# Attention written out tile by tile, PE's order by single heads, and one reciprocal for all sums of a tile

### Which function is being tuned?

```python
def step(state, inp):
    At, ut = inp
    new = jnp.einsum('bhij,bhj->bhi', At, state) + ut
    return (new, new)

h = _rmsnorm(x, norm_w)                                  # x: 8 x 512 x 256
v = (h @ W_v.T).reshape(B, T, H, M)                      # H = M = 16
gates = softmax((h @ W_a.T).reshape(B, T, H, M, M + 1))  # over the last axis
a0, A = gates[..., 0], gates[..., 1:]
_, ys = jax.lax.scan(step, zeros(B, H, M), (A over time, a0 * v over time))
return x + ys @ W_out.T
...
x = x + 0.5 * ffn(layernorm(x))
x = x + attention(layernorm(x))
x = x + 0.5 * ffn(layernorm(x))
```

### What was edited?

The loop is gone: all 36 rounds are written out, with constants in the waits. PE makes the logits of a pair head by head and signals each head; it first turns the maxima of the pair two back, makes one head, subtracts those maxima, and makes the other head. Where another small product shares the buffer, it comes first, and the subtraction precedes both heads. ScalarE's order follows. VectorE waits for one head's logits, not for the pair's. The 16 reciprocals of 16 sums in each tile become one operation on 16 x 16 values, at the tile's first step.

```diff
 
         def iterations(eng, body):
 
-            for it in range(LAG_A):
-                body(it, it // 2, it % 2, turn_of(it))
-            with eng.Fori(0, (TILES - 2 * LAG_A) // 6) as q:
-                for u in range(LAG_A, LAG_A + 6):
-                    body(6 * q + u, 3 * q + u // 2, u % 2, turn_of(u))
-            for it in range(TILES - LAG_A, TILES + LAG_A):
-                body(it, it // 2, it % 2, turn_of(it))
-
-        def turn_of(it):
-
-            return PAIRS_OF_HEADS * it % 3
+            for it in range(TILES + LAG_A):
+                body(it, it // 2, it % 2)
+
+        def slot(it, j):
+
+            return (PAIRS_OF_HEADS * it + j) % 3
+
+        def last_user(j):
+
+            return (0, j - 3) if j >= 3 else (1, j - 3 + PAIRS_OF_HEADS)
 
...
             def slot_free(it, j):
 
-                if not (early(it, 1) and j < 3):
-                    pe.wait_ge(ex_ok, PAIRS_OF_HEADS * it + j - 2)
-                if j == 2 and on(it, LAG_A):
-                    pe.wait_ge(ot_full, it - LAG_A + 1)
-                if j == 4:
-                    pe.wait_ge(v_sb, it + 1)
-                if j == 5 and ahead(it):
-                    pe.wait_ge(ht_full, it + 2)
-                if j == 7 and on(it, LAG_A):
-                    pe.wait_ge(o_sb, it - LAG_A + 1)
-
-            def logits(par, j, r):
-                for s in range(2):
-                    h = 2 * j + s
-                    last = product(lp[r][:, s, 0:GATE], ht[par], [x[:, :, h * GATE:(h + 1) * GATE] for x in wa])
-                last.then_inc(l_ps, 1)
+                back, i = last_user(j)
+                if early(it, back):
+                    return
+                pe.wait_ge(ex_ok, PAIRS_OF_HEADS * (it - back) + i + 1)
+                if i == 1:
+                    pe.wait_ge(v_sb, it - back + 1)
+                if i == 2 and ahead(it - back):
+                    pe.wait_ge(ht_full, it - back + 2)
+                if i == 4 and on(it - back, LAG_A):
+                    pe.wait_ge(o_sb, it - back - LAG_A + 1)
+                if i == 7 and on(it - back, LAG_O):
+                    pe.wait_ge(ot_full, it - back - LAG_O + 1)
+
+            def logits(par, j, s, r):
+                h = 2 * j + s
+                product(lp[r][:, s, 0:GATE], ht[par], [x[:, :, h * GATE:(h + 1) * GATE] for x in wa]).then_inc(l_ps, 1)
 
...
+            def beside_product(it, j, par, r):
+
+                if j == 1 and on(it, 0):
+                    values(par, r)
+                elif j == 2 and on(it, 0) and ahead(it):
+                    h_transpose(it + 1, 1 - par, r)
+                elif j == 4 and on(it, LAG_A):
+                    out_product(it, r)
+                elif j == 7 and on(it, LAG_O):
+                    out_transpose(it, r)
+                else:
+                    return False
+                return True
+
+            def body(it, q, par):
                 for j in range(PAIRS_OF_HEADS):
+                    r = slot(it, j)
+                    i = (j - 2) % PAIRS_OF_HEADS
+                    of = it - 1 if j < 2 else it
+                    subtracting = 0 <= of < TILES
+                    if subtracting:
+                        turn_maxima(of, i, slot(of, i))
                     if on(it, 0):
                         slot_free(it, j)
                     elif j == 4:
                         pe.wait_ge(ex_ok, PAIRS_OF_HEADS * TILES)
+                        pe.wait_ge(ot_full, it - LAG_A + 1)
                     elif j == 7 and on(it, LAG_O):
                         pe.wait_ge(o_sb, it - LAG_A + 1)
                     if j == 0 and on(it, 0):
                         pe.wait_ge(ht_lo, it + 1)
-                    r = (rot + j) % 3
-                    if j == 1 and on(it, 0):
-                        values(par, r)
-                    if j == 2 and on(it, 0) and ahead(it):
-                        h_transpose(it + 1, 1 - par, r)
-                    if j == 4 and on(it, LAG_A):
-                        out_product(it, r)
-                    if j == 7 and on(it, LAG_O):
-                        out_transpose(it, r)
-                    if on(it, 0):
-                        logits(par, j, r)
-                    if j == 0 and on(it, 1):
-                        subtract(it - 1, PAIRS_OF_HEADS - 1, (rot + 2) % 3)
-                    if on(it, 0):
-                        if j >= 2:
-                            subtract(it, j - 2, (r + 1) % 3)
-                        if j >= 1:
-                            turn_maxima(it, j - 1, (r + 2) % 3)
-                if on(it, 0):
-                    subtract(it, PAIRS_OF_HEADS - 2, (rot + PAIRS_OF_HEADS - 2) % 3)
-                    turn_maxima(it, PAIRS_OF_HEADS - 1, (rot + PAIRS_OF_HEADS - 1) % 3)
+                    if beside_product(it, j, par, r):
+                        if subtracting:
+                            subtract(of, i, slot(of, i))
+                        if on(it, 0):
+                            logits(par, j, 0, r)
+                            logits(par, j, 1, r)
+                    else:
+                        if on(it, 0):
+                            logits(par, j, 0, r)
+                        if subtracting:
+                            subtract(of, i, slot(of, i))
+                        if on(it, 0):
+                            logits(par, j, 1, r)
 
...
-            def body(it, q, par, rot):
-                if on(it, 1):
-                    exponential(it - 1, 1 - par, PAIRS_OF_HEADS - 1, q - (1 if par == 0 else 0), (rot + 2) % 3)
-                if on(it, LAG_A):
-                    out_columns(it - LAG_A, (rot + 2) % 3)
+            def body(it, q, par):
                 for j in range(PAIRS_OF_HEADS):
-                    r = (rot + j - 2) % 3
-                    if on(it, 0):
-                        if j >= 2:
-                            exponential(it, par, j - 2, q, r)
-                        if j >= 1:
-                            copy_maxima(it, j - 1, (r + 1) % 3)
-                        if j == 3:
-                            values(it, par, r)
-                        if j == 4 and ahead(it):
-                            h_columns(it + 1, 1 - par, r)
-                        if j == 5 and (not isinstance(it, int) or it + 2 < TILES):
-                            h_row(it + 2, par)
-                            x_self(it + 2)
+                    i = (j - 2) % PAIRS_OF_HEADS
+                    r = slot(it - 1 if j < 2 else it, i)
+                    if j < 2 and on(it, 1):
+                        copy_maxima(it - 1, i, r)
+                        exponential(it - 1, 1 - par, i, q - (1 if par == 0 else 0), r)
+                    if j == 1 and on(it, LAG_A):
+                        out_columns(it - LAG_A, r)
+                    if j >= 2 and on(it, 0):
+                        copy_maxima(it, i, r)
+                        exponential(it, par, i, q, r)
+                    if j == 3 and on(it, 0):
+                        values(it, par, r)
+                    if j == 4 and on(it, 0) and ahead(it):
+                        h_columns(it + 1, 1 - par, r)
+                    if j == 5 and (not isinstance(it, int) or it + 2 < TILES):
+                        h_row(it + 2, par)
+                        x_self(it + 2)
                     if j == 6 and on(it, LAG_A):
                         output(it - LAG_A, r)
-                if on(it, 0):
-                    exponential(it, par, PAIRS_OF_HEADS - 2, q, (rot + PAIRS_OF_HEADS - 2) % 3)
-                    copy_maxima(it, PAIRS_OF_HEADS - 1, (rot + PAIRS_OF_HEADS - 1) % 3)
 
...
-            def maximum(it, h, rot):
+            def maximum(it, par, h):
                 j = h // 2
-                r = (rot + j) % 3
-                if h % 2 == 0:
-                    dve.wait_ge(l_ps, PAIRS_OF_HEADS * it + j + 1)
+                r = slot(it, j)
+                dve.wait_ge(l_ps, HEADS * it + h + 1)
...
-            def invert(k, kpar, t):
-                sums = step_g[kpar][:, t, GATE:ROW]
+            def invert(k, kpar):
+                sums = step_g[kpar][:, :, GATE:ROW]
                 dve.reciprocal(sums, sums).then_inc(inv_ok, 1)
 
-            def body(it, q, par, rot):
+            def body(it, q, par):
                 scan = on(it, LAG_S)
                 k = it - LAG_S
                 sg = step_g[par]
 
                 def other_work(place):
                     if place == 0 and scan:
-                        invert(k, par, 0)
+                        invert(k, par)
                     if place == 0 and on(it, LAG_S + 1):
                         keep(k - 1)
-                    if place % 3 == 1 and scan and place // 3 + 1 < STEPS:
-                        invert(k, par, place // 3 + 1)
                     if place % 3 == 2 and on(it, 0):
-                        maximum(it, place // 3, rot)
+                        maximum(it, par, place // 3)
...
                     other_work(3 * t + 1)
                     if scan:
```

(31 more changed lines are left out.)

### Where does the old version spend its time?

How to read it: one execution, slowest core, us unless ns; L and a number is a source line. 1 busy time by engine, 2 the same in 40 slices (tenths; PEclk the granted TensorE clock), 3 DMA queues, 4 the chain that set the end, 5 groups by cost and what they waited for, 6 DMA issues and landing times. The chain is left out here.

```text
span 2103.5 us, 46275 instructions
## 1 busy us (share of the span) xinstructions
PE 1618.4 (77%) x14384; PEld 1295.0 (62%) x14385; DVE 1453.0 (69%) x4222; ACT 822.6 (39%) x1554; POOL 915.6 (44%) x1293
## 2 busy tenths in 40 slices
PE   2675999999972777767767767777258899999983
PEld 2564899999951454544544535545156799999972
DVE  6574555445486499979979979999957655455474
ACT  4553544444431333323333333333152344444431
POOL 1266322222074666656656656666201622222065
PEclk9987999999975999999999999999559999999997
DMA  9400223322252688777777777888524022212135
GB/s 205 166 1 24 73 90 99 100 90 95 78 170 68 160 216 208 191 184 198 198 184 192 204 179 191 210 207 210 118 68 198 26 61 65 65 60 65 46 96 150
DMA packets 214638, 273.89 MB, mean 130 GB/s; under 512 B 78672, under 2 KB 194128, under 8 KB 210128
## 3 DMA queue, kind: packets, MB, share of 16 engines
q1 hardware_dynamic: 200720, 234.65, 41.8%
q0 software_dynamic: 13760, 37.26, 6.5%
HBM read 149.70 MB, written 122.16 MB: 129 GB/s over the span
## 5 line engine op out<-in xcount | busy, mean ns | idle before, releaser
L458 PE MATMUL psum<-work,expert_weights 128*128 128x256 f16 x5280 | 634.7, 279 | 34.0 <-DVE work L872 27.7
L458 PEld LDWEIGHTS psum<-work,expert_weights 128*128 (+1 forms) x5280 | 526.0, 100 | 109.8 <-issue 18.5
L1195 PE MATMUL psum<-gate_weights,work 128*128 128x272 f16 (+1 forms) x3840 | 457.0, 273 | 139.1 <-ACT expert_weights L1330 58.0
L1195 PEld LDWEIGHTS psum<-gate_weights,work 128*128 128x128 f16 x3840 | 338.0, 100 | 218.7 <-ACT expert_weights L1330 121.2
L986 POOL DMA_INDIRECT work<-token_rows,tokens_of_slots x156 | 147.7, 947 | 467.3 <-PE psum L383 440.2
L870 DVE SCALAR_TENSOR_TENSOR work<-work,psum 128x512 f32<-128x512 f32 x220 | 151.1, 687 | 289.1 <-ACT work L651 288.8
L1330 ACT ACTIVATE expert_weights<-psum 128x544 f32<-128x544 f32 x256 | 159.8, 624 | 463.6 <-PE psum L1228 463.6
L473 PE MATMUL psum<-expert_weights,work 128*128 (+1 forms) x2640 | 326.6, 274 | 6.5 <-DVE work L878 6.5
L473 PEld LDWEIGHTS psum<-expert_weights,work 128*128 128x128 f16 x2640 | 254.6, 98 | 36.2 <-issue 5.9
L878 DVE TENSOR_TENSOR work<-work 128x512 f16<-128x512 f32 x220 | 159.2, 724 | 165.7 <-ACT work L658 165.7
L658 ACT ACTIVATE work<-work 128x512 f16<-128x512 f32 x220 | 138.5, 630 | 337.8 <-DVE work L872 337.6
(11 more groups left out here) (153 smaller groups left out, 1445.4 us busy)
## 6 DMA issues: line engine op xcount, KB each, us to landing
gates<-expert_weights SPq DMA_DIRECT2D x128, 576.0 KB, 5.1
expert_weights<-gates SPq DMA_DIRECT2D x128, 576.0 KB, 7.4
slot_outputs<-gate_weights SPq DMA_DIRECT2D x78, 256.0 KB, 2.1
expert_weights<-in_w SPq DMA_DIRECT2D x18, 512.0 KB, 10.9
split_weights<-expert_weights SPq DMA_DIRECT2D x18, 512.0 KB, 2.8
expert_weights<-split_weights SPq DMA_DIRECT2D x1, 9216.0 KB, 37.5
token_rows<-gate_weights SPq DMA_DIRECT2D x2, 4096.0 KB, 14.8
expert_weights<-in_W_a SPq DMA_DIRECT2D x17, 256.0 KB, 4.3
```

The source lines that it names most:

```text
L458: last = pe.matmul(ps[:, h, c * ITEM:(c + 1) * ITEM], g.wf[:, bass.ds(wbase + off, P)], xt[par][:, lx, k], start=(i == 0), stop=(i == 5))
L1195: last = pe.matmul(out, left[:, l, k], right[r][:, k], start=(i == 0), stop=(i == 5))
```

### What were the times without the change?

| what | value |
|---|---|
| time, median of 3 | 2108.07 us (2106.67 to 2108.54) |
| profiled execution | 2105.3 us, span 2103.5 us |
| PE busy | 1618.4 us (77%) |
| VectorE (DVE) busy | 1453.0 us (69%) |
| ScalarE (ACT) busy | 822.6 us (39%) |
| GpSimd (POOL) busy | 915.6 us (44%) |
| transposes of L1244, of two tiles one after the other | start at 1199.91 and 1224.16 us |

### Faster or slower?

Change in run time: -2.6%.

The changed kernel takes 2053.46 us (2052.57 to 2054.30), where the kernel before took 2107.37 us beside it: ratio 0.9744, 95% interval 0.9727 to 0.9761, or 54 us less. The forecast was 2047 us, range 2022 to 2074.

The account below looks back on a forecast made before the run. The prediction took VectorE to bound the attention stage. It summed 27 us for the loop's returns, 26 us for the reciprocals and 8 us for PE's order to 61 us less, about 2047 us, range 2022 to 2074.

Parts of the forecast that it names:

- the loop's returns: At the loop's three returns VectorE's busy time falls; each costs some 9 us, so writing the loop out saves 27 us.
- the reciprocals: In VectorE's steps, 0.07 to 0.09 us of each is on the path; one of 0.4 us instead saves 26 us.
- PE's order: Subtraction between two heads lets the exponential run under the second, sparing VectorE's small stalls: 0.2 to 0.3 us a tile, 8 us.
- VectorE bounds the stage: In the attention stage VectorE is the bound, busy 11.58 of 12 us undisturbed, against PE's 7.83 and less for ScalarE.
- The way to a slower end: PE, awaiting both maxima of the pair two back, lets VectorE run dry 2.5 us a tile: 2135 us; slower 0.04.

### Why was the prediction right in its time and wrong in its terms?

**The main cause.** Two parts of the change gain and one loses. With the loop written out alone the kernel took 2062.51 us against 2108.12 us, 45.6 us less. With the new order of PE and ScalarE besides (16 small reciprocals, VectorE waiting for pairs) it took 2007.35 us, another 55.2 us less; the signal for each head then changes nothing that can be told apart (2006.25 us). Making the 16 reciprocals one gives 47.2 us back: 2053.46 us. So -45.6 - 55.2 - 1.1 + 47.2 = -54.7 us, against 54 us measured beside other runs of the kernel before; the four follow one another, so they add up by themselves, and in another order each would have another size. The forecast of 61 us less was 27 us for the loop's returns, 26 us for the reciprocals and 8 us for PE's order. That the sum came close was luck: 19 us too little for the loop and 48 us too little for the order stood against 73 us too much for the reciprocals.

**The returns of the loop: right, but not all of the loop.** The prediction gave three returns 9 us each. The kernel before shows what a return is; idle time in brackets stands before an instruction, with what ended it:

```profile
1231.28 0.42 DVE L1541 TENSOR_TENSOR expert_weights<-expert_weights,psum 128x256 f32<-128x256 f32 x1 [3.14 <-issue]
...
1236.41 2.40 PEld L1195 LDWEIGHTS psum<-gate_weights,work 128*128 128x128 f16 x12 [8.12 <-issue]
...
1239.36 0.44 DVE L1487 TENSOR_REDUCE work<-psum 128x16 bf16<-128x272 f32 x1 [4.82 <-PE psum L1195]
```

PE stands for 8.12 us with nothing that the profile shows to wait for, VectorE for 3.14 us, and then VectorE waits 4.82 us for PE. The Trainium skill, Runtime: NRT & Kernel Launch, "Instruction fetch mechanics", says that a taken branch out of the window being prefetched forces a fetch before execution can go on, and that straight code is streamed; the trace agrees in that the written-out tiles show no such hole. That the holes are such fetches, no run here shows. But the gain was 45.6 us and not 27: away from the returns a tile of the loop took 24.64 us, a written-out one 23.85 us. The step that failed is the term's size: it compared stretches of the loop with each other, and never a tile of the loop with a written-out one. The kernel before had some: behind its loop three tiles took 23.64 to 23.85 us, which the prediction took for the same steady pace.

**The reciprocals: wrong in both halves.** The prediction put 0.07 to 0.09 us of each small reciprocal on the path, and the large one at 0.4 us, from a sum over 272 values that takes 0.45 us. In straight code the small one costs nothing: a step takes 1.36 us with it and without it. The large one takes 1.74 us, and 1.66 us pass from its start to that of the next operation (1190.30 to 1191.96 in the changed kernel). 240 values more cost 1.74 - 0.24 = 1.50 us, 6.25 ns a value, while a multiply of 256 values takes 0.41 us in all. So a tile takes 23.60 us instead of 22.11 us: 1.49 x 32 = 48 us, measured 47.2. The Trainium skill, VectorE: DVE Perf Modes, "First, the fixed hardware budget", says that a reciprocal runs as an iterative divide with a repeat count of 8; the trace agrees in direction, with 6.25 ns a value against the multiply's 0.41 us for 256.

The small one was not on the path in the loop of the kernel before either. The last step of a tile there has no reciprocal between its sum (L1546) and its scaling (L1551):

```profile
1202.69 0.45 DVE L1546 TENSOR_REDUCE psum<-expert_weights 128x16 f32<-128x272 f32 x1
1203.26 0.18 DVE L1551 TENSOR_TENSOR psum<-psum,expert_weights 128x16 f32<-128x16 f32 x1
1203.35 0.43 DVE L1487 TENSOR_REDUCE work<-psum 128x16 bf16<-128x272 f32 x1
```

Its scaling starts 0.57 us behind the sum's start, and the next maximum 0.66 us; with a reciprocal between it was 0.56 and 0.67 us (1216.67 to 1217.23 and 1217.34). In straight code the next maximum comes after 0.57 us, with or without one. So the 0.1 us belongs to the loop and not to the reciprocal. It also went when, in the loop, the 16 reciprocals became one; the scaling's wait for a count that rises with each step then became a wait for one count a tile. That this wait is the reason was not tried. At 16 x 0.09 = 1.4 us a tile the saving nearly paid for the 1.5 us of the large reciprocal: with that change alone four tiles of the loop took 98.45 us against 98.8 us, and the kernel, which lost in the rounds written out around the loop, took 4 us more (2112.07 us).

**PE's order: the mechanism right, the size wrong by seven.** The prediction let the exponential of a pair run under PE's second head, and expected 8 us because PE "is not the bound". In straight code the old order set the pace: PE's loads waited 87.1 us in 520 us for the exponential that frees one of the three buffers, and VectorE stood for PE's logits three times a tile. Its own work needs 22.11 us a tile; with the old order a tile took 23.85 us, 1.74 us more, and 1.74 x 32 = 56 us. The three steps of a tile with such a wait were 0.58 to 0.59 us longer in the median than with the new order, 1.75 us together. With the new order neither wait is left. The signal for each head took only 12.4 us off when it was given to the old order alone; which part of the new order, PE's or ScalarE's, does it was not taken apart. Busy shares hid this: PE 76% and VectorE 92% busy with the loop written out, in a ring in which each waits for the other through ScalarE. The page of the kernel before had a warning:

```profile
L1487 DVE TENSOR_REDUCE work<-psum 128x16 bf16<-128x272 f32 x512 | 221.6, 435 | 66.8 <-PE psum L1195 65.2
```

and the page of the changed kernel has this:

```profile
L1495 DVE TENSOR_REDUCE work<-psum 128x16 bf16<-128x272 f32 x512 | 219.9, 429 | 28.2 <-PE psum L1194 28.2
```

VectorE idled 66.8 us ahead of the maxima, nearly all for PE, and 28.2 us after. But all of the 28.2 us and some 36 of the 66.8 us lie in the first two tiles, ahead of the scan. Of the rest, 11.2 us are waits at the three returns (3.96, 2.40 and 4.82 us), and some 19 us are small waits in the running stage, over twice the 8 us that the prediction allowed. Even that is a third of the 55 us. In the loop VectorE's own steps were 0.1 us longer, which left PE more time in a tile; with the loop written out and the old order the waits behind the first two tiles were some 40 us, 29.9 us of them in a stretch of 520 us.

**VectorE bounds the stage: right only once the order is new.** Then tiles follow each other at 22.11 or 23.60 us to 0.01 us, and PE waits for VectorE.

**The way to a slower end did not come.** PE's wait for both maxima of the pair two back did not let VectorE run dry: from 860 to 1400 us VectorE has no wait for PE's logits.

### What carries over to other kernels?

- Price an operation from a row of the same operation, at two sizes if there are any. An operation that is cheap at 16 values can be several times dearer per value than a copy, and 16 small ones that hide behind a dependency can be free where one large one is not: 0 against 47 us here.
- An engine that is 92% busy isn't yet the bound. Compare its own work for one period with the period, and follow the ring of waits through the other engines: a new order of work on an engine that was 76% busy, and on ScalarE behind it, gave 55 us.
- Parts of a change don't add. The loop cost 46 us with the old order (16 reciprocals) and 20 us with the new one (one reciprocal); take them apart in the state in which they will end up.

### What did the runs show of the hardware that was not expected?

- VectorE's reciprocal of float32 took 0.24 us for 16 values and 1.74 us for 256: 6.25 ns for each value more.
- A reciprocal between a sum and the scaling that needs the sum added nothing in straight code: from the sum's start to the next maximum 0.58 us with it (1013.13 to 1013.71) and 0.57 us without (1004.65 to 1005.22).
- In the loop the same operations followed each other less closely: from reciprocal to scaling 0.21 us (1217.02 to 1217.23 in the kernel before), in straight code 0.16 us (1013.49 to 1013.65). The loop's steps without a reciprocal lost the same time in the kernel before. In the loop the waits stand on register values and in straight code on constants. That this is the reason was not tried.
- A return of the loop cost some 9 us with the old order of PE and 3 us with the new one. With the old order and one reciprocal it still cost 8.7 to 9.2 us, so the fall came with the order: PE's holes were 2.5 to 3.7 us with the new order and not 7.7 to 8.1 us, and VectorE, which stood 3.1 to 4.0 us, then 1.6 to 2.7 us, and then for PE, now stood 2.7 to 3.1 us once. Why PE's holes are shorter was not settled.
